# Queries projected, rotated and scaled two slots further ahead of their transposes, in four buffers

## The diff under test

The projection of queries, their rotation, norm statistics and scaling get slots that lie two earlier; their transposes keep theirs. The rotated queries had one buffer for each half of a clip and now have two, by the parity of the clip, so that the addition waits for the transposes of two clips before in place of one.

```diff
-    at_q = by_slot(HALVES, lambda m: 4 * (m // 2) - 9 + 2 * (m % 2))
-    at_rms = by_slot(HALVES, lambda m: 4 * (m // 2) - 7 + 2 * (m % 2))
-    at_qm = by_slot(HALVES, lambda m: 4 * (m // 2) - 6 + 2 * (m % 2))
+    at_q = by_slot(HALVES, lambda m: 4 * (m // 2) - 11 + 2 * (m % 2))
+    at_rms = by_slot(HALVES, lambda m: 4 * (m // 2) - 9 + 2 * (m % 2))
+    at_qm = by_slot(HALVES, lambda m: 4 * (m // 2) - 8 + 2 * (m % 2))
     at_qt = by_slot(HALVES, lambda m: 4 * (m // 2) - 5 + 2 * (m % 2))
...
-    qr = tq[:, 2 * 16 * DH:3 * 16 * DH].rearrange("p (h d) -> p h d", h=2)
+    qr = (tq[:, 2 * 16 * DH:3 * 16 * DH].rearrange("p (h d) -> p h d", h=2), sb("aqr", [T, 2, 8 * DH]))
...
             pe.wait_ge(S["qm"], m + 1)
             for p in range(4):
-                last = pe.transpose(ps[:, QT, p * T:(p + 1) * T], qr[:, h, p * 2 * DH:(p + 1) * 2 * DH],
+                last = pe.transpose(ps[:, QT, p * T:(p + 1) * T], qr[m // 2 % 2][:, h, p * 2 * DH:(p + 1) * 2 * DH],
                                     K["ident"])
...
         def add_q(m):
             i, h = m // 2, m % 2
             po.wait_ge(S["rope"], m + 1)
-            if i >= 1:
-                po.wait_ge(S["qt"], m - 1)
-            po.tensor_tensor(qr[:, h, :], t1[:, h, :], t2[:, h, :], ALU.add).then_inc(S["qr"], 1)
+            if i >= 2:
+                po.wait_ge(S["qt"], m - 3)
+            po.tensor_tensor(qr[i % 2][:, h, :], t1[:, h, :], t2[:, h, :], ALU.add).then_inc(S["qr"], 1)
 
         def scale_q(m):
             h = m % 2
             po.wait_ge(S["rq"], m + 1)
             po.wait_ge(S["qr"], m + 1)
-            q = qr[:, h, :].rearrange("p (h d) -> p h d", h=8)
+            q = qr[m // 2 % 2][:, h, :].rearrange("p (h d) -> p h d", h=8)
```

## What the kernel has to compute

```python
h = _L0_tok_ref(x, ...)
h = h + _L0_attn_ref(_layernorm(h, axis=-1), wq, wkv, wo, q_norm_w, k_norm_w)
h = h + _L0_ffn_ref(_layernorm(h, axis=-1), ...)

def _L0_attn_ref(x, wq, wkv, wo, q_norm_w, k_norm_w):   # x: 64 x 128 x 64
    q = x @ wq.T                                        # 16 heads of 64
    kv = x @ wkv.T
    k, v = (kv[..., :N_KV * D_HEAD], kv[..., N_KV * D_HEAD:])
    ...
    q = _rmsnorm(_rope(q), q_norm_w)
    k = _rmsnorm(_rope(k), k_norm_w)
    ...
    scores = jnp.einsum('bqgtd,bqgsd->bqgts', q, k) * scale
    scores = jnp.where(mask[None, None, None], scores, NEG)
    attn = jax.nn.softmax(scores, axis=-1)
    out = jnp.einsum('bqgts,bqgsd->bqgtd', attn, v)
    ...
    return out @ wo.T
```

## Baseline

| what | value |
| --- | --- |
| median of 3 runs | 2002.34 us (2000.19 to 2002.82) |
| profiled execution, its own time | 1997.97 us |
| its span in the trace | 1996.0 us |
| granted TensorE clock, mean of the span | 0.98 |
| busy: TensorE matmul, VectorE, ScalarE, GpSimd | 1837.9, 1531.6, 1361.6, 925.8 us |

### One profiled run, no edit

The page is one execution under the profiler, slowest core; times in us unless marked ns, Lnnn a source line. Parts: engine busy times, 40 slices in busy tenths (PEclk is TensorE's granted clock), DMA queues, the critical chain, the costliest instruction groups (busy, mean ns, idle before and its releaser), DMA issues.

```text
span 1996.0 us, 35014 instructions
## 1 busy us (share of the span) xinstructions
PE 1837.9 (92%) x10533; PEld 1272.1 (64%) x10533; DVE 1531.6 (77%) x3372; ACT 1361.6 (68%) x3865; POOL 925.8 (46%) x1544
## 2 busy tenths in 40 slices
PE   3999999999999959999978989999999999999998
PEld 2778888788888748877755555555555555554444
DVE  5788888888888755666558887888888887786765
ACT  1567677776767633444448888888888888886665
POOL 1222222232222200322358888888888888884200
PEclk9999999999999979999959999999999999999999
DMA  3211111111111000000000000000000000004454
GB/s 104 83 47 33 45 36 40 41 35 46 33 45 32 13 0 1 1 0 1 1 1 1 1 2 1 2 1 2 1 1 2 1 2 2 1 1 168 187 194 175
DMA packets 30518, 69.02 MB, mean 35 GB/s; under 512 B 14108, under 2 KB 14748, under 8 KB 28028
## 3 DMA queue, kind: packets, MB, share of 16 engines
q1 hardware_dynamic: 30332, 66.78, 10.2%
HBM read 45.12 MB, written 2.36 MB: 24 GB/s over the span
## 4 chain that ended last, share of the span: by engine, by line
PE 28%; POOL 16%; issue 9%; DVE 7%; ACT 3%; POOLq 0%; DVEq 0%; ACTq 0%
POOL apb L1559 4%; POOL atq L1545 4%; POOL atq L1552 4%; PE ps L65 3%; PE ps L67 3%; PE ps L66 3%; PE ps L1191 3%; PE ps L1762 3%; PE ps L1173 2%; PE ps L1203 1%; ACT apb L1446 1%; PE ps L1748 1%; PE ps L1186 1%; DVE atq L1277 1%; PE ps L1749 1%
## 5 line engine op out<-in xcount | busy, mean ns | idle before, releaser
L1446 ACT ACTIVATE apb<-ps,amx 128x128 f32<-128x128 f32 x1024 | 360.1, 365 | 88.8 <-DVE amx L1317 88.7
L1559 POOL TENSOR_TENSOR apb<-apb,arc 128x512 f32<-128x512 f32 x256 | 267.8, 1046 | 77.3 <-DVE arc L1325 75.1
L1317 DVE TENSOR_REDUCE amx<-ps 128x4 f32<-128x512 f32 x256 | 175.6, 686 | 115.6 <-PE ps L1191 115.4
L1446 ACT ACTIVATION_READ_ACCUMULATOR apb<-ps,amx 128x1 f32 x1024 | 209.9, 205 | 0.0
L583 POOL TENSOR_TENSOR h0h<-h0h,const 128x1 fp32r<-128x1 f32 x256 | 46.7, 217 | 338.3 <-DVE h0l L479 338.3
L65 PE MATMUL ps<-h0h,w123h 128*128 128x512 f32 x512 | 203.5, 398 | 0.0
L67 PE MATMUL ps<-h0h,w123l 128*128 128x512 f32 x512 | 202.9, 396 | 0.0
L66 PE MATMUL ps<-h0l,w123h 128*128 128x512 f32 x512 | 202.8, 396 | 0.0
L1545 POOL TENSOR_TENSOR atq<-atq 128x512 f32<-128x512 f32 x128 | 162.8, 1272 | 64.7 <-DVE atq L1279 60.4
L479 DVE SCALAR_TENSOR_TENSOR h0l<-ps,h0h 128x1024 fp32r<-128x1024 f32 x128 | 156.1, 1219 | 46.6 <-ACT h0h L383 46.6
L1203 PEld LDWEIGHTS ps<-const,apb 128*128 128x128 f32 x1024 | 107.9, 141 | 120.1 <-DVE apT L1332 81.8
(11 more groups left out here) (316 smaller groups left out, 4996.0 us busy)
## 6 DMA issues: line engine op xcount, KB each, us to landing
h<-gates SPq DMA_DIRECT2D x8, 2048.0 KB, 7.0
atq<-gates SPq DMA_DIRECT2D x8, 2048.0 KB, 7.0
x0k<-x0h SPq DMA_DIRECT2D x128, 72.0 KB
x<-in_x SPq DMA_DIRECT2D x32, 192.0 KB, 2.5
x0k<-x0l SPq DMA_DIRECT2D x64, 72.0 KB
x0k<-x0h SPq DMA_DIRECT2D x64, 48.0 KB
out<-akT SPq DMA_DIRECT2D x16, 128.0 KB, 1.9
x0k<-x0l SPq DMA_DIRECT2D x32, 48.0 KB
```

Of the source, the lines that this page charges most:

```text
L1317: ve.tensor_reduce(mx[:, n % 4, :], ps[:, SB[n % 3], :].rearrange("p (h s) -> p h s", h=4), AX_X, ALU.max, negate=True).then_inc(S["mx"], 1)
L1446: last = ac.activation(pb[:, i % 2, head, :], ps[:, SB[n % 3], h * T:(h + 1) * T], ACT.Exp, bias=mx[:, k, h:h + 1], accum_out=sm[:, i % 2, ...
L1559: po.tensor_tensor(p, p, rc[:, i % 2, 4 * k:4 * k + 4].unsqueeze(2).to_broadcast([T, 4, T]), ALU.mult).then_inc(S["pn"], 1)
```

## Measured

The kernel now needs 3.3% less time.

The changed kernel takes 1932.97 us (1930.25 to 1933.8, 4 runs) against 2001.26 us for the kernel before in the same session: a ratio of 0.9665 (95% interval 0.9652 to 0.9678), 68 us less.

The account below looks back on a forecast made before the run. The prediction took a lap through VectorE, GpSimd and TensorE to set the attention's pace, with no engine full. Of 63 us TensorE idle before the query transposes, two thirds kept: 2002 - 42 = 1960 us, range 1942 to 1984.

Parts of the forecast that it names:

- The mechanism: Attention: TensorE's query transposes wait for GpSimd's scaling, closing a lap through VectorE, GpSimd and TensorE; 63.1 us idle, removed by the change.
- Nothing is added: Attention slots: each odd one keeps one projection, rotation and addition, each even one a scaling, same order; only the half differs.
- The most there is to gain is 63 us: TensorE before the query transposes: removing its idle wait for the scaling gains at most 63 us; floor 552.75 us in 600.
- Two thirds kept: Attention: 63 x 2/3 = 42 us stays gained; the rest returns as waits for VectorE's work or GpSimd's normalization.
- The way to the other side: Attention: all 63 us move to the wait before probability transposes, and early query work delays last pooling; 2006 us, slower 0.04.

## Afterwards

### Why the prediction was too small

The main cause of the gain is one wait. Before the change TensorE stood before most groups of query transposes (98 of 126, by the times of their starts) until GpSimd had scaled that half, one slot earlier, and the scores, maxima and next rotation stood behind it. Two more slots of distance, with a second pair of buffers, took 68 us off. With only that wait put back, the changed kernel took 1993.63 us (ratio to the kernel before 0.9975), so almost all of the gain was gone. With the transposes moved two slots later, in place of the query work two slots earlier, it took 1932.01 us (0.9666).

**The mechanism: right.** The prediction named the lap from the rotation on VectorE through addition, normalization and scaling on GpSimd to the transposes on TensorE. After the change GpSimd's share of the chain of waits that ended last fell from 16% to 4% of the span, and the matmul side's idle time before the query transposes fell from 63.2 us to nothing.

**"Nothing is added": right.** The engines have the same work: VectorE 1531.6 us busy before and 1525.3 after, GpSimd 925.8 and 921.0. With the buffers alone, all slots as before, the ratio was 0.9991 (0.9978 to 1.0004).

**"The most there is to gain is 63 us": wrong, the first step that failed.** It took the idle time that the profile shows as the whole wait, and TensorE's busy time as a floor. It had itself said that this busy time hides short waits, and still put them at nothing in the sum. The span fell by 1996.0 - 1928.3 = 67.7 us, and that is TensorE's idle time less by 46.7 us (158.1 to 111.4) and its busy time less by 21.0 us (1837.9 to 1816.9), for the same 10533 matmuls. Busy time fell because part of the wait was counted in it. The lines of TensorE's timeline before (start us, us) show how:

```profile
...
1334.28 0.40 PE L1164 MATMUL ps<-wl,axx 128*128 128x512 f32 x1
1335.10 0.63 PE L1173 MATMUL ps<-const,atq 128*128 128x128 f32 x4 [0.42 <-POOL atq L1552]
...
```

and after:

```profile
...
1318.68 0.39 PE L1164 MATMUL ps<-wl,axx 128*128 128x512 f32 x1
1318.91 0.60 PE L1173 MATMUL ps<-const,aqr 128*128 128x128 f32 x4
...
```

The second pass of the projection is shown as 0.40 us long, but after the change the next matmul starts 0.23 us after it. So a wait that shows as 0.42 us cost 0.59 us. Summed over the whole trace, the time from the start of that second pass to the start of the transposes behind it is 108.0 us before (126 times) and 29.9 us after (125 times). The wait thus cost about 78 us, where the profile shows 62 us of idle time at the same places; some 16 us of it were counted as busy. A row of the trace before hinted at this: the weight loads of the same transposes were idle for 102.4 us, 99 times, against 84 waits of 63.1 us on the matmul side. It overstates the wait, but it spoke against 63 us as the most. A smaller part of the 21.0 us is the clock, told below.

The Trainium skill states in "Perfetto Trace Analysis", section "Identifying the Most-Contended Engine", that the busy share of matmuls is not a good measure of how close a kernel is to the roofline, because pipelined TensorE instructions look smaller in the trace. This case's traces agree that it is no good measure, but here it was too large: 21.0 us of it went with the wait.

**"Two thirds kept": near, but worked out from nothing.** The prediction kept 42 of the 63 us of idle time, a share that no row gave. Measured, 46.7 us were kept. The place to which the rest went was right: idle time before the probability transposes, for VectorE's copy of the ones before, grew from 4.6 to 18.7 us on the matmul side, 14.1 us against the 21 us that the prediction gave back. That no more came back was not tested by itself. It fits that VectorE's maxima, which stand before those copies, had themselves been late for want of scores (115.6 us of idle time before them, 59.7 after), and that the other engines had room to follow: in the 775 us from the first scores to the last, VectorE, GpSimd and ScalarE were busy for 630, 638 and 645 us. The sum with the terms as measured is 63.2 + 21.0 - 14.1 = 70.1 us, less 2.4 us more idle in other places, 67.7 us. Of the 26 us by which 42 was too small, 21.0 are the busy time that had been put at nothing, and 4.7 the share.

**The way to the other side** (all 63 us moving to the next wait, and a late start of the attention, 2006 us) happened only for those 14 us, and the first transposes of queries started 0.8 us later (1025.9 us in place of 1025.1).

### What to carry to other kernels

When in-order engines exchange data in a ring, find the step where one waits for another's result of the slot just before, and put more slots between producer and consumer; here either one could be moved (1932.97 and 1932.01 us), and the buffers had to grow with the distance, or the ring closed elsewhere: with the slots moved and the buffers left as they were, the kernel took 2119.35 us. Size such a gain from the start-to-start times around the waiting instruction, with and without the wait, rather than from the idle time shown, and before you call another engine the next limit, see whether its own waits are for the same ring.

### What was not expected of the hardware

TensorE's granted clock fell inside the attention before the change, after four of its longer waits for the scaling of queries. One of them, in TensorE's timeline of the trace before (start us, us):

```profile
...
1197.17 0.63 PE L1173 MATMUL ps<-const,atq 128*128 128x128 f32 x4 [1.75 <-POOL atq L1552]
...
1198.16 1.94 PE L1191 MATMUL ps<-akT,aqT 64*128 64x128 f32 x16
...
```

Three windows of the trace before, 2 us each (busy us of TensorE's matmuls first, granted clock third from the end):

```profile
...
1196.00:1198.00 2.00, 0.83 (x6) 0.58 (x6) 1.93 (x5) 1.97 (x11) 2.00 (x4) 1.00 0.00 0
1198.00:1200.00 2.00, 2.00 (x18) 1.65 (x16) 0.04 (x1) 1.16 (x4) 1.82 (x2) 0.59 0.00 0
1200.00:1202.00 2.00, 2.00 (x10) 1.13 (x10) 1.60 (x4) 1.16 (x7) 1.03 (x2) 0.56 0.00 0
...
```

A mean of 0.56 to 0.59 is mostly time at the lower level, 1.2 of 2.4 GHz. The 16 matmuls of scores that fell into this stretch took 1.94 us, where 1.16 is usual. In the trace before there are four such groups (1.94, 1.69, 2.08 and 1.92 us), together 3.0 us longer. The waits before them show as 1.75, 2.19, 2.73 and 2.32 us; between 1100 and 1700 us ten others of 1.74 to 1.79 us were followed by no such fall.

By windows of 10 us from 1050 us to the end of the attention, the clock withheld 6.9 us of full speed before, and 1.7 us after, the latter all from 1050 to 1060 us. (From 1030 to 1050 us both traces are still partly at the lower level.) With the wait put back alone in the changed kernel it withheld 11.9 us again, and with the transposes moved two slots later, which also removes the wait, 1.7 us; each is one execution. So the wait cost up to about 5 us more than its own length in the trace before. With the 16 us that were counted as busy behind the projection, this comes to about the 21 us by which the busy time fell; smaller differences on either side were not separated.
